# Last experts read their first weights tile by tile from memory, and the first loads move into the fourth attention's queue

## The chip, the cores and the metric

The program runs on one NeuronCore of a Trainium2 chip, in one launch. The metric is the time of the whole program on the device in microseconds, the median of the runs. TensorE's granted clock has two levels here, 1.2 and 2.4 GHz, which the profile writes as 0.50 and 1.00.

## The reference, cut to what matters

Two sequences of 1024 tokens with 256 features pass through four pairs of cross attention and a feed-forward part. The last feed-forward part is a mixture of eight experts (`m3` in the kernel), of which each token uses two:

```python
gates = jax.nn.softmax(x @ Wg + bg, axis=-1)
_, top_idx = jax.lax.top_k(gates, K)          # E = 8 experts, K = 2
g = g / jnp.maximum(jnp.sum(jnp.abs(g), axis=-1, keepdims=True), EPS)
h = jnp.einsum('btd,edh->bteh', x, W1) + b1[None, None]     # 256 -> 1024
h = jax.nn.gelu(h, approximate=False)
eo = jnp.einsum('bteh,ehd->bted', h, W2) + b2[None, None]   # 1024 -> 256
return jnp.einsum('bte,bted->btd', g, eo)
```

Everything is float32. One expert's first weights, W1, are 256 x 1024 numbers, 1 MB.

## The kernel before

The program is a row of stages. Each is an `nc.Block()` in which every engine has its own list of instructions, written out in the order in which it runs them. Engines wait for each other by semaphores inside a block, and at its end all five meet in a barrier: each drains its own pipeline and reports, GpSimd gathers the reports and releases them, and they branch into the next block. No planner or cost table sets an order here; it is the order of the code.

The fourth attention (`fourth_attention`) works on 16 tiles of 128 tokens. For each it also makes the routing: the two best experts, the place of the token among those of its expert, and two scatters of the normalized row into `m3_xbuf` in memory, issued by GpSimd (L391). When all tiles are counted, DVE works out a table in a chain of small steps, `then(...)`, which count up the semaphore `tabling`: `ahead.owner[t]` is the expert to which tile t of the last stage belongs, `ahead.at[t]` is where its rows begin in `m3_xbuf`, and `ahead.at` is the last step (L569). SP's list in this block loads the inputs and the second weights of the experts, and stores the attention's result into `out` pair by pair (L373).

The last experts (`wide_experts`) run over N = 39 tiles of 128 rows. `every_step` writes the phases of consecutive tiles into each other; TensorE's step t is:

```python
every_step(N, (0, turn), (1, up), (2, down))
```

`turn` (L2637) transposes token tile t, `up` (L2652) multiplies tile t-1 by its expert's first weights (32 matmuls), `down` (L2663) multiplies tile t-2 by the second weights (16). DVE copies the turned tile out of PSUM (L2691), ScalarE applies the GELU (L2679), DVE adds the second bias (L2719) and weights the rows (L2724), and GpSimd adds them to `out` by a scatter that waits for the landing of the one before (L2624).

First weights come in two ways. For tiles 0 to 8 (`FETCHED` is 9) SP reads the owner's number from the table into a register and loads 1 MB into one of three buffers (`load_w1`, L2594). Meanwhile it loads the weights of all eight experts into an on-chip table (`load_every_w1`, L2597). From tile 9 on DVE copies the owner's weights out of that table into one of the three buffers (`copy_w1`, L2700). Token tiles go into three buffers (`load_x`, L2604). SP's order at the start of the block is the weights of tile 0, then the waits for the scatters (L2608), then per tile: its token tile, the next tile's weights, one expert of the table.

Of the kernel before, what the change touches and what calls it, by code (L numbers as in the profile page):

```python
# [22 lines left out]
P = 128  # L23
# [177 lines left out]
class Ahead:  # L201
# [3 lines left out]
    def __init__(self, k, m, d):  # L205
# [25 lines left out]
        if m is not M0:  # L231
# [3 lines left out]
            if m is M3:  # L235
                self.b2, self.owner, self.at = s.sb("b2", [P, m.e, D]), s.sb("owner", [1, m.ntiles], I32), s.sb("at", [1, m.ntiles], I32)
                self.here = s.sb("here", [P, m.ntiles])
            if m is M2:
# [61 lines left out]
def fourth_attention(nc, k, d):  # L300
# [10 lines left out]
    with ExitStack() as ctx:  # L311
# [40 lines left out]
        with nc.Block() as block:  # L352
            @block.sync
            def _(sp):
# [43 lines left out]
            def _(dve):  # L398
# [170 lines left out]
                then(nc.vector.tensor_copy(ahead.at[:, :], ownerf[0:1, :]))  # L569

# [164 lines left out]
TOP_EPS = 1e-12  # L735

# [1822 lines left out]
def wide_experts(nc, k, m, d, r):  # L2559
# [3 lines left out]
    HC, R, N, NX, NY, NW, FETCHED = m.hidden // P, m.tile, m.ntiles, 3, 4, 3, m.e + 1  # L2563
    ahead = r.ahead
    with ExitStack() as ctx:
        s = Scope(k, ctx, m.name + "e")
        xb, xt = [s.sb(f"xb{i}", [R, WIDE_PAYLOAD]) for i in range(NX)], s.pair("xt", [P, DC, R])
        w1, h_t = [s.sb(f"w1{i}", [P, DC, m.hidden]) for i in range(NW)], s.pair("ht", [P, HC, R])
        every_w1 = s.sb("w1", [P, m.e, DC, m.hidden])
# [5 lines left out]
        x_in, w1_in, picking, found = s.sems("xin", NX), s.sems("w1in", NW), s.sem("picking"), s.sem("found")  # L2575
        every_w1_in, w1_copied = s.sem("everyw1in"), s.sem("w1copied")
# [7 lines left out]
        with nc.Block() as block:  # L2584
            @block.sync
            def _(sp):
# [3 lines left out]
                def load_w1(t):  # L2590
                    if t >= NW:
                        sp.wait_ge(made, 2 * (t - NW + 1))
                    e = owner(sp, t)
                    sp.dma_start(w1[t % NW][:, :, :], d["w1"][bass.ds(e, 1), :, :].rearrange("o (c p) f -> p (o c) f", p=P)).then_inc(w1_in[t % NW], 16)  # L2594

                def load_every_w1(e):
                    sp.dma_start(every_w1[:, e, :, :], d["w1"][e].rearrange("(c p) f -> p c f", p=P)).then_inc(every_w1_in, 16)  # L2597

                def load_x(t):
# [3 lines left out]
                    at = sp.value_load(ahead.at[0:1, t:t + 1], min_val=0, max_val=m.rows // R - 1)  # L2603
# [1205 lines left out]
```

## Time and profile before

| | |
|---|---|
| three runs | 2342.46, 2342.65, 2345.71 us |
| median | 2342.65 us |
| profiled execution, span from first to last instruction | 2341.2 us |
| TensorE matmuls busy, share of the span | 2090.4 us, 89% |
| VectorE (DVE) / ScalarE / GpSimd busy | 1155.5 / 930.8 / 652.2 us |
| mean granted TensorE clock | 0.938 |

The span is the profiled execution's own time as the profile gives it; it leaves out what lies before the first and behind the last instruction. The busy shares are averages over eight stages with different limits. Of them only the last one, from about 2032 us to the end, and the 20 us in front of it are touched by the change, so the views below are of that part. "SPq" in a row is SP's queue of instructions; the time of a DMA row there is that of issuing it, not of the transfer. "issue" is time in which the engine waited for nothing that the profile shows.

### The profile page before, as it was taken

The numbers are of one execution on the slowest core, as the hardware profiler recorded it, in microseconds if no ns is written. First come the engines' busy times: TensorE is split into PE (matmuls) and PEld (weight loads), VectorE is DVE, ScalarE is ACT, GpSimd is POOL, SyncE is SP. The second block draws the span as 40 slices with busy tenths as digits, with TensorE's granted clock in tenths as the row PEclk, the third lists the DMA queues.
The fourth block names the chain that finished last, engine by engine and source line by source line (L and its number), as shares of the span: only waits on it lengthen the run. The fifth ranks groups of instructions, "written<-read, shape, count | busy, mean of one in ns | idle before, by whom it ended". The sixth has DMA issues, their size and how long they took to land. (4 is left out here: it accounts for less than half of the span.)

```text
span 2341.2 us, 38218 instructions
## 1 busy us (share of the span) xinstructions
PE 2090.4 (89%) x12396; PEld 1569.1 (67%) x12396; DVE 1155.5 (49%) x4116; ACT 930.8 (40%) x2973; POOL 652.2 (28%) x568
## 2 busy tenths in 40 slices
PE   8996899776999989899989979979997799599998
PEld 5764488554667745467764558758886577489997
DVE  4886244365777732377763347722221465423332
ACT  3652132233666632266663125412221466133332
POOL 0377556522122210022211002222223022213332
PEclk8997799978999999899999979979998899699999
DMA  6601299875920020100000072111220801372221
GB/s 228 267 16 35 93 322 341 234 246 160 343 104 10 9 62 0 38 10 10 10 12 1 1 257 97 36 42 31 35 38 10 288 28 35 139 253 37 36 35 19
DMA packets 155370, 232.21 MB, mean 99 GB/s; under 512 B 36585, under 2 KB 123604, under 8 KB 154262
## 3 DMA queue, kind: packets, MB, share of 16 engines
q1 hardware_dynamic: 125750, 201.55, 24.7%
q0 software_dynamic: 29424, 28.21, 6.8%
q8 instruction: 103, 1.69, 0.3%
q14 instruction: 93, 0.76, 0.1%
HBM read 142.88 MB, written 101.04 MB: 104 GB/s over the span
## 5 line engine op out<-in xcount | busy, mean ns | idle before, releaser
L3058 POOL TENSOR_TENSOR la_invnorm<-la_clamped,all_minushalf 128x16 f32<-128x16 f32 x32 | 92.9, 2903 | 372.7 <-DVE la_clamped L3123 372.7
L2679 ACT ACTIVATE m3e_ht<-m3e_h_bank,m3w_b 128x128 f32<-128x128 f32 x312 | 89.1, 369 | 188.8 <-PE m3e_h_bank L2652 188.8
L3205 ACT ACTIVATE la_probs<-la_probs,la_nb,la_invnorm 128x256 f32<-128x256 f32 x256 | 150.1, 591 | 5.1 <-DVE la_nb L3145 5.1
L2652 PE MATMUL m3e_h_bank<-m3e_xt,m3e_w 128*128 128x128 f32 x1248 | 147.4, 277 | 0.0
L2624 POOL DMA_INDIRECT out<-m3e_y,m3e_dest x39 | 82.0, 2102 | 225.4 <-DVE m3e_y L2724 223.4
L2652 PEld LDWEIGHTS m3e_h_bank<-m3e_xt,m3e_w 128*128 128x128 f32 x1248 | 144.3, 194 | 0.1
L2663 PE MATMUL m3e_y_bank<-m3w_w,m3e_ht 128*128 x624 | 141.0, 379 | 0.0
L881 POOL DMA_INDIRECT m_xbuf<-m0w_rows,m0w_slots x128 | 127.8, 998 | 37.5 <-issue 36.0
L2843 ACT ACTIVATE m2e_ht<-m2e_h_bank,m2w_b 128x270 f32<-128x270 f32 x128 | 62.2, 487 | 178.7 <-PE m2e_h_bank L2808 178.6
L2783 POOL DMA_INDIRECT m_sum<-m2e_y,m2e_dest x48 | 70.2, 1463 | 199.3 <-DVE m2e_y L2891 193.8
L2663 PEld LDWEIGHTS m3e_y_bank<-m3w_w,m3e_ht 128*128 128x128 f32 x624 | 115.7, 190 | 14.1
L2435 POOL DMA_INDIRECT m_sum<-m0e_y,m0e_dest x64 | 98.9, 1545 | 82.9 <-DVE m0e_y L2544 52.8
L2808 PE MATMUL m2e_h_bank<-m2e_xt,m2w_w 128*128 128x270 f32 x512 | 121.2, 394 | 0.0
L2818 PE MATMUL m2e_y_bank<-m2e_ht,m2w_w 128*128 128x270 f32 x512 | 119.3, 391 | 0.0
L3140 DVE CUSTOM_DVE_ANT_0 la_probs<-la_score_bank,lo_shut 128x256 f32<-128x256 f32 x256 | 97.9, 420 | 33.2 <-PE la_score_bank L3282 33.2
L2808 PEld LDWEIGHTS m2e_h_bank<-m2e_xt,m2w_w 128*128 128x128 f32 x512 | 96.6, 191 | 19.0
L2818 PEld LDWEIGHTS m2e_y_bank<-m2e_ht,m2w_w 128*128 128x128 f32 x512 | 96.0, 190 | 18.3
L2691 DVE COPY m3e_xt<-m3e_turned_bank 128x256 f32<-128x256 f32 x39 | 16.6, 424 | 178.9 <-PE m3e_turned_bank L2637 178.9
L2460 PE MATMUL m0e_gu_bank<-m0e_xt,m0w_wgu 128*128 128x128 f32 x768 | 93.0, 279 | 0.0
L2460 PEld LDWEIGHTS m0e_gu_bank<-m0e_xt,m0w_wgu 128*128 128x128 f32 x768 | 90.1, 195 | 0.6 <-issue 0.6
L639 PE MATMUL a_score_bank<-a_fold,a_xnt 128*128 128x462 f32 (+1 forms) x192 | 75.8, 537 | 7.7 <-DMA a_fold<-a_dram_fold 3.9
L3402 DVE SCALAR_TENSOR_TENSOR lf_hidt<-lf_a_bank,lo_b,lf_gelu 128x512 f32<-128x512 f32 x40 | 30.0, 750 | 105.5 <-ACT lf_gelu L3464 105.3
(486 smaller groups left out, 4806.0 us busy)
## 6 DMA issues: line engine op xcount, KB each, us to landing
m0w_wgu<-in_m_gu SPq DMA_DIRECT2D x32, 768.0 KB, 10.0
m_xbuf<-all_zeros SPq DMA_DIRECT2D x38, 528.0 KB, 5.9
m3e_w<-in_m_w SPq DMA_DIRECT2D x17, 1024.0 KB, 5.0
m2w_w<-in_m_w SPq DMA_DIRECT2D x16, 1024.0 KB, 12.6
m0e_wd<-in_m_down SPq DMA_DIRECT2D x32, 384.0 KB, 11.1
m_xbuf<-all_zeros SPq DMA_DIRECT2D x16, 576.0 KB, 6.4
m0w_xb<-m_xbuf SPq DMA_DIRECT2D x32, 288.0 KB, 8.2
m_sum<-all_zeros SPq DMA_DIRECT2D x16, 512.0 KB, 7.2
```

What stands on the lines that cost most here:

```text
L881: nc.gpsimd.indirect_dma_start(k.slot_buffers[m.name][0][:, :], bass.IndirectOffsetOnAxis(ahead.slots[:, t, i:i + 1], 0), ahead.rows[t % R ...
L2435: nc.gpsimd.indirect_dma_start(sums[j][:, :], bass.IndirectOffsetOnAxis(dest[q % NY][:, i:i + 1], 0), y[q % NY][:, i, :], None, bounds_che ...
L2460: last = nc.tensor.matmul(gu_ps[u][:, i * 512 + j * P:i * 512 + (j + 1) * P], wgu[q % NG][:, i * DC + c, j * P:(j + 1) * P], xt[u][:, c, i ...
L2624: nc.gpsimd.indirect_dma_start(k.out[:, :], bass.IndirectOffsetOnAxis(dest[:, t:t + 1], 0), y[t % NY][:, :], None, bounds_check=B * S - 1, ...
L2652: last = nc.tensor.matmul(h_ps[t % 2][half][:, i * R:(i + 1) * R], w1[t % NW][:, c, f0:f0 + P], xt[t % 2][:, c, :], start=c == 0, stop=c = ...
L2663: last = nc.tensor.matmul(y_ps[t % 2][0:R, 0:D], h_t[t % 2][:, c, :], ahead.w2[:, bass.ts(e, 1), c, :].rearrange("p o f -> p (o f)"), star ...
L2679: last = nc.scalar.activation(h_t[t % 2][:, 4 * half + i, :], h_ps[t % 2][half][:, i * R:(i + 1) * R], m.act, bias=ahead.b1[:, bass.ds(e * ...
L2808: last = nc.tensor.matmul(h_ps[n % 3][:, 0:N], ahead.w1[:, h // 2, c, f * P:(f + 1) * P], xt[h % 2][:, c, :], start=c == 0, stop=c == DC - 1)
L2818: last = nc.tensor.matmul(y_ps[c][:, 0:N], ahead.w2[:, h // 2, f, c * P:(c + 1) * P], h_t[h % 2][:, f, :], start=f == 0, stop=f == HC - 1)
L3058: nc.gpsimd.tensor_tensor(inv_norm[t % 2][:, :], clamped[t % 2][:, :], k.minus_half[:, :], ALU.pow).then_inc(powered.sem, 1)
L3140: last = nc.vector.tensor_tensor_reduce(probs[u][:, hh, :], score_ps[j][:, i * 2 * P:(i + 1) * 2 * P], lo.shut[:, int(t % TB == 0), :], 1. ...
L3205: last = nc.scalar.activation(probs[u][:, hh, :], probs[u][:, hh, :], ACT.Exp, bias=nb[u][:, hh:hh + 1], scale=inv_norm[u][:, hh:hh + 1], ...
```

## The change

The on-chip table of all first weights and DVE's copies out of it are taken away. Every tile's first weights are loaded from memory into one of five buffers (three before), and there are four token buffers (three before). Three buffers of each kind, and the semaphores of all, now belong to `Ahead`, so that they exist during the fourth attention. There SP, behind its stores, waits for the table (17 steps, `TABLE_STEPS`), asks for tile 0's first weights, waits for the scatters, asks for token tiles 0 to 2 and for the first weights of tiles 1 and 2. In the last block SP goes on with tile 3. ScalarE runs one small activation with the GELU ahead of its loop. The computation is the same.

```diff
             if m is M3:
+                self.w1 = [s.sb(f"w1{i}", [P, DC, m.hidden]) for i in range(EARLY)]
+                self.xb = [s.sb(f"xb{i}", [m.tile, WIDE_PAYLOAD]) for i in range(EARLY)]
+                self.w1_in, self.x_in = s.lasting_sems("w1in", 5), s.lasting_sems("xin", 4)
+    def load_owned_w1(self, sp, t):
+        n = len(self.w1_in)
+        e = sp.value_load(self.owner[0:1, t:t + 1], min_val=0, max_val=self.m.e - 1)
+        sp.dma_start(self.w1[t % n][:, :, :], self.d["w1"][bass.ds(e, 1), :, :].rearrange("o (c p) f -> p (o c) f", p=P)).then_inc(self.w1_in[t % n], 16)
+    def load_tile(self, sp, t):
+        n, rows = len(self.x_in), self.m.tile
+        at = sp.value_load(self.at[0:1, t:t + 1], min_val=0, max_val=self.m.rows // rows - 1)
+        sp.dma_start(self.xb[t % n][:, :], self.xbuf[bass.ts(at, rows), :]).then_inc(self.x_in[t % n], 16)
...
 # fourth_attention, SP, behind the stores of the result
+                sp.wait_ge(tabling, TABLE_STEPS)
+                ahead.load_owned_w1(sp, 0)
+                for i, sem in enumerate(scattered):
+                    sp.wait_ge(sem, 16 * K * len(range(i, T, R)))
+                for t in range(EARLY):
+                    ahead.load_tile(sp, t)
+                for t in range(1, EARLY):
+                    ahead.load_owned_w1(sp, t)
...
+TABLE_STEPS = 17
+EARLY = 3
...
 # wide_experts
-    HC, R, N, NX, NY, NW, FETCHED = m.hidden // P, m.tile, m.ntiles, 3, 4, 3, m.e + 1
+    HC, R, N, NX, NY, NW = m.hidden // P, m.tile, m.ntiles, len(ahead.x_in), 4, len(ahead.w1_in)
...
-                load_w1(0)
-                for i, sem in enumerate(ahead.scattered):
-                    sp.wait_ge(sem, 16 * m.top * len(range(i, T, len(ahead.scattered))))
-                for t in range(N):
-                    load_x(t)
-                    if t + 1 < FETCHED:
-                        load_w1(t + 1)
-                    if t < m.e:
-                        load_every_w1(t)
+                for t in range(EARLY, N):
+                    if t >= NX:
+                        sp.wait_ge(turned, t - NX + 1)
+                        sp.wait_ge(found, 2 * (t - NX + 1))
+                    ahead.load_tile(sp, t)
+                    if t >= NW:
+                        sp.wait_ge(made, 2 * (t - NW + 1))
+                    ahead.load_owned_w1(sp, t)
...
             def _(act):
                 act.wait_ge(ahead.weights_in, 16 * ahead.weights_n)
+                nc.scalar.activation(first[:, :], ahead.b1[:, 0:1], m.act)
...
-                every_step(N, (0, copy_w1), (0, copy_x), (0, pick), (3, add_b2), (0, weigh), (3, weigh_y))
+                every_step(N, (0, copy_x), (0, pick), (3, add_b2), (0, weigh), (3, weigh_y))
```

Where SP's instructions stand. Its list at the end of the fourth attention and the start of the last block, before; `m3e_w10` is weight buffer 0, `m3e_xb0` token buffer 0, `m3e_w1` the table of all experts, and the two branches are the end of the block and the start of the next:

```order
L373 DMA out<-all_x 128x2x256 x8
L352 UNCONDITIONAL_BRANCH
L2585 UNCONDITIONAL_BRANCH
L2588 ISA
L2582 TENSOR_LOAD m3w_owner
L2582 ISA x2
L2594 ISA
L2594 DMA m3e_w10<-in_m3_w1 128x2x1024
L2603 TENSOR_LOAD m3w_at
L2603 ISA x2
L2604 ISA
L2604 DMA m3e_xb0<-m3_xbuf 128x264
```

All loads of the experts stand behind the barrier. Now, at the same place (buffers of `Ahead` are named `m3w_`):

```order
L387 DMA out<-all_x 128x2x256 x8
L262 TENSOR_LOAD m3w_owner
L262 ISA x2
L263 ISA
L263 DMA m3w_w10<-in_m3_w1 128x2x1024
L267 TENSOR_LOAD m3w_at
L267 ISA x2
L268 ISA
L268 DMA m3w_xb0<-m3_xbuf 128x264
L267 TENSOR_LOAD m3w_at
L267 ISA x2
L268 ISA
```

The weights of tile 0 and the token tiles moved ahead of the barrier. What stands at the block's end now, with the last two weight loads:

```order
L268 DMA m3w_xb2<-m3_xbuf 128x264
L262 TENSOR_LOAD m3w_owner
L262 ISA x2
L263 ISA
L263 DMA m3w_w11<-in_m3_w1 128x2x1024
L262 TENSOR_LOAD m3w_owner
L262 ISA x2
L263 ISA
L263 DMA m3w_w12<-in_m3_w1 128x2x1024
L366 UNCONDITIONAL_BRANCH
L2610 UNCONDITIONAL_BRANCH
```

SP reaches the barrier behind five loads, where before it reached it behind its last store.

## Rows read from the trace of the kernel before

**Rows 1.** Chain that ended last, two of its longest pieces: start us, us, what

```profile
2037.43 6.57 DMA m3e_xb<-m_xbuf
...
2073.71 9.00 DMA m3e_xb<-m_xbuf
```

**Rows 2.** Windows, core 0: stretch, its us, engines' busy time, PEclk, DMA share, GB/s

```profile
2036.00:2044.00 8.00, 0.66 (x2) 0.29 (x2) 0.74 (x4) 0.00 (x0) 0.00 (x0) 0.50 1.03 412
...
2060.00:2098.00 38.00, 36.88 (x253) 33.98 (x254) 7.14 (x30) 11.43 (x40) 7.78 (x5) 1.00 0.91 297
...
2105.20:2322.40 217.20, 217.20 (x1500) 203.42 (x1499) 78.46 (x209) 68.61 (x240) 67.28 (x30) 1.00 0.22 34
```

**Rows 3.** Timeline 2050 to 2345: first products of tiles 1, 7, 37

```profile
2050.01 3.74 PE L2652 MATMUL m3e_h_bank<-m3e_xt,m3e_w 128*128 128x128 f32 x32
...
2097.97 3.74 PE L2652 MATMUL m3e_h_bank<-m3e_xt,m3e_w 128*128 128x128 f32 x32
...
2315.40 3.74 PE L2652 MATMUL m3e_h_bank<-m3e_xt,m3e_w 128*128 128x128 f32 x32
```

**Rows 4.** Timeline 2026 to 2050: start us, us, engine, line, tiles, [idle before]

```profile
2027.41 0.43 DVE L569 CAST m3w_at<-a_ownerf 1x39 int32<-1x39 f32 x1
...
2038.64 0.66 PE L2637 MATMUL m3e_turned_bank<-all_ident,m3e_xb 128*128 128x128 f32 x2 [15.87 <-DMA m3e_xb<-m_xbuf]
...
2039.40 0.42 DVE L2691 COPY m3e_xt<-m3e_turned_bank 128x256 f32<-128x256 f32 x1 [11.57 <-PE m3e_turned_bank L2637]
...
2044.05 0.69 PE L2637 MATMUL m3e_turned_bank<-all_ident,m3e_xb 128*128 128x128 f32 x2 [4.75 <-DMA m3e_xb<-m_xbuf]
...
2044.53 5.42 PE L2652 MATMUL m3e_h_bank<-m3e_xt,m3e_w 128*128 128x128 f32 x32
```

**Rows 5.** SP's queue, timeline 2000 to 2110

```profile
2011.18 0.37 SPq L373 DMA_DIRECT2D out<-all_x  x1
2033.30 0.40 SPq L2594 DMA_DIRECT2D m3e_w<-in_m_w  x1
2034.65 0.36 SPq L2604 DMA_DIRECT2D m3e_xb<-m_xbuf  x1
...
2036.21 0.47 SPq L2597 DMA_DIRECT2D m3e_w<-in_m_w  x1
2037.43 0.35 SPq L2604 DMA_DIRECT2D m3e_xb<-m_xbuf  x1
2038.55 0.38 SPq L2594 DMA_DIRECT2D m3e_w<-in_m_w  x1
```

**Rows 6.** Groups by line, 2105.2 to 2322.4

```profile
L2700 DVE COPY m3e_w<-m3e_w 128x2048 f32 x29 | 35.6, 1227 | 11.6 <-PE m3e_h_bank L2652 11.2 <-issue 0.4
```

**Rows 7.** Tile m3e_w, 2033 to 2042: first weights, issue to landing

```profile
DMA to landing us min/median/max: 4.9/4.9/4.9
```

**Rows 8.** Chain 2015 to 2033: SP's first register load for the first weights

```profile
2032.29 0.49 SPq L2582
```

**Rows 9.** Tile a_slots, 2018 to 2032: the last row scatters and their landing

```profile
L391 POOL DMA_INDIRECT m_xbuf<-a_rows,a_slots x8: 973/974/976, 2018.6 to 2028.1; - x8
...
DMA to landing us min/median/max: 2.4/2.4/3.0
```

**Rows 10.** Line L352, the barrier behind the fourth attention: durations ns, starts us

```profile
L352 SPq DRAIN  x1: 123/123/123, 2011.6 to 2011.6; - x1
...
L352 POOLq DRAIN  x1: 7552/7552/7552, 2024.4 to 2024.4; - x1
...
L352 PEldq EVENT_SEMAPHORE  x1: 51/51/51, 2032.1 to 2032.1; - x1
```

**Rows 11.** Page, part 6: store of the attention's result, issue to landing

```profile
out<-all_x SPq DMA_DIRECT2D x8, 256.0 KB, 2.2
```

**Rows 12.** Timeline around the first weight products: ScalarE's table load

```profile
2048.26 1.28 ACT L2679 ACT_TABLE_LOAD   x1 [27.00 <-PE m3e_h_bank L2652]
```

**Rows 13.** Tile out, 2055 to 2100: the adding scatters' landing

```profile
DMA to landing us min/median/max: 3.9/4.1/6.2
```

More of the change, by code:

```diff
@@ L569, in _ @@
                 then(nc.vector.tensor_copy(ahead.at[:, :], ownerf[0:1, :]))
+                assert step == TABLE_STEPS
             @block.scalar
@@ L2559, in wide_experts @@
 def wide_experts(nc, k, m, d, r):
-    HC, R, N, NX, NY, NW, FETCHED = m.hidden // P, m.tile, m.ntiles, 3, 4, 3, m.e + 1
     ahead = r.ahead
+    HC, R, N, NX, NY, NW = m.hidden // P, m.tile, m.ntiles, len(ahead.x_in), 4, len(ahead.w1_in)
     with ExitStack() as ctx:
         s = Scope(k, ctx, m.name + "e")
-        xb, xt = [s.sb(f"xb{i}", [R, WIDE_PAYLOAD]) for i in range(NX)], s.pair("xt", [P, DC, R])
-        w1, h_t = [s.sb(f"w1{i}", [P, DC, m.hidden]) for i in range(NW)], s.pair("ht", [P, HC, R])
-        every_w1 = s.sb("w1", [P, m.e, DC, m.hidden])
+        ahead.xb += [s.sb(f"xb{i}", [R, WIDE_PAYLOAD]) for i in range(EARLY, NX)]
+        ahead.w1 += [s.sb(f"w1{i}", [P, DC, m.hidden]) for i in range(EARLY, NW)]
+        xb, xt, w1, h_t = ahead.xb, s.pair("xt", [P, DC, R]), ahead.w1, s.pair("ht", [P, HC, R])
+        first = s.sb("first", [P, 1])
         y = [s.sb(f"y{i}", [R, D]) for i in range(NY)]
@@ L2574, in wide_experts @@
         h_ps = [[s.bank(f"h{u}{half}") for half in range(2)] for u in range(2)]
-        x_in, w1_in, picking, found = s.sems("xin", NX), s.sems("w1in", NW), s.sem("picking"), s.sem("found")
-        every_w1_in, w1_copied = s.sem("everyw1in"), s.sem("w1copied")
+        x_in, w1_in, picking, found = ahead.x_in, ahead.w1_in, s.sem("picking"), s.sem("found")
         turned, copied, made, acted = (s.sem(n) for n in ("turned", "copied", "made", "acted"))
@@ L2602, in load_x @@
                         sp.wait_ge(found, 2 * (t - NX + 1))
-                    at = sp.value_load(ahead.at[0:1, t:t + 1], min_val=0, max_val=m.rows // R - 1)
-                    sp.dma_start(xb[t % NX][:, :], r.xbuf[bass.ts(at, R), :]).then_inc(x_in[t % NX], 16)
-                load_w1(0)
-                for i, sem in enumerate(ahead.scattered):
-                    sp.wait_ge(sem, 16 * m.top * len(range(i, T, len(ahead.scattered))))
-                for t in range(N):
-                    load_x(t)
-                    if t + 1 < FETCHED:
-                        load_w1(t + 1)
-                    if t < m.e:
-                        load_every_w1(t)
+                    ahead.load_tile(sp, t)
+                    if t >= NW:
+                        sp.wait_ge(made, 2 * (t - NW + 1))
+                    ahead.load_owned_w1(sp, t)
             @block.gpsimd
```

23 lines of the change are left out of this document (2 added, 21 removed).

## Prediction

> **What bounds the kernel now.** Everything the diff touches lies behind 2011 us, so I read the end of the run only. First the chain that ended last [rows 1]: from 2037 us it runs through the last experts, and its only long pieces that are not TensorE's are transfers of a token tile, four of them, the first 6.57 us and the third 9.00 us. Then the windows [rows 2]: from 2105 to 2322 us TensorE is busy for all of 217.20 us at the full granted clock while the DMA moves 34 GB/s; from 2060 to 2098 it is busy 36.88 of 38 us while the DMA moves 297 GB/s; from 2036 to 2044 it is busy 0.66 of 8 us while the DMA is full, at 412 GB/s. So two different limits share this stage: TensorE for the long part, transfers for its first 60 us. Only the second can be won back here, and the reader should keep the two apart, since a share over the whole stage would hide the second.
>
> How much that is comes out of the first products of the tiles [rows 3]. From tile 7 to tile 37 they stand 217.43 us apart, 7.248 us a tile. From tile 1 to tile 7 there are 47.96 us where six periods are 43.49: **4.47 us** are lost there, in waits for token tiles (3, 6 and 8) whose transfers queue behind 2 MB of weights per tile. Ahead of tile 1 stands the start [rows 4]: the first turn at 2038.64, the second only at 2044.05 (it waited 4.75 us for token tile 1), and the first product at 2044.53. SP's queue [rows 5] says why: token tile 1 is issued at 2037.43, behind three loads of 1 MB.
>
> **The change part by part.**
>
> *Steady tiles.* DVE's copy of first weights goes: 1.23 us a tile [rows 6]. DVE is not what TensorE waits for in the window with 217.20 of 217.20 us busy [rows 2], so it is worth nothing. In its place 1 MB a tile comes from memory: 1.05 MB in 7.248 us is 145 GB/s, with the 34 GB/s of now 179 GB/s, less than the 297 GB/s under which tiles kept their period wherever their token tile was there [rows 2]. A tile's weights are asked for when the product five tiles ahead is done, some 29 us before they are needed; they land 4.9 us after issue [rows 7]. SP spends about 2.3 us a tile on both loads (below), of 7.25. Worth 0; the last tiles and the end behind them stay as they are.
>
> *First tiles.* The eight loads of the whole table go, so 1 MB a tile is asked for in place of 2 MB, and there are four token buffers in place of three, each asked for some four tiles ahead. By the same comparison of rates I take all of the lost 4.47 us back. Bounds: 0 (the waits stay) and 4.47 (nothing more is lost than that). I take **4.5**: the wait needs the queue in front of the token tile, and that queue is halved.
>
> *Start.* This is a sum along SP's queue, since the barrier behind the fourth attention now ends when SP has issued five loads in it, and every engine waits for it.
> - The table of owners is complete at 2027.84 [rows 4]. SP then loads the register and issues the first weights: from 2032.29 [rows 8] to 2033.70 [rows 5] this took 1.41 us, so it is done at 2029.3. It hides under the wait for the scatters.
> - The last scatter of rows starts at 2028.1 and scatters land 2.4 us after issue, 3.0 at most [rows 9]: SP passes at 2030.6, at worst 2031.1. What is queued behind this wait is the three token tiles, the two weights, and the barrier.
> - Token tile 0 with its two waits took from 2033.70 to 2035.01, 1.31 us. Token tile 1 took from 2036.68 to 2037.78, 1.10; weights from there to 2038.93, 1.15 [rows 5]. So 1.31 + 2 x 1.10 + 2 x 1.15 = 5.81 us, and SP is through at 2036.4.
> - Branch and drain: in before SP's last store ended at 2011.55 and its drain at 2011.73 [rows 5, 10], 0.18 us. That store lands 2.2 us after issue [rows 11], so the drain did not wait for it. The release: GpSimd's drain ended at 2031.95, the others went on past 2032.1 [rows 10], 0.15 to 0.2 us. GpSimd's own drain is hidden then. Together TensorE goes on at 2036.8 and turns tile 0 at 2036.85, in place of 2038.64: **1.8 us** earlier.
> - By then token tiles 0 to 2 are there. The first product needs the turn and DVE's copy, 0.76 + 0.42 us in [rows 4], and about 0.1: 1.3 us behind the turn, where it was 5.89 us: **4.6 us**. First product at 2038.15, not 2044.53.
> - The second weights are issued near 2034.8, land after 4.9 us [rows 7] and about 1 us for three token tiles ahead of them: 2040.7; tile 1 needs them near 2043.6. The third, issued at 2035.9 behind 1 MB (2.55 us at 412 GB/s), are there by 2043.4 and needed near 2050.8. No new wait.
> - The clock is at half (0.50) in the window of the first turns [rows 2]; TensorE now begins after a pause a little shorter. The first product took 5.42 us [rows 4], part of it at the half clock. All of it at full would be 3.74 [rows 3], all of it at half 7.5: at most 1.7 us less or 2.1 more. I take no difference, since in both kernels a long pause lies ahead of it.
> - ScalarE's table load, 1.28 us [rows 12], now comes before the products. It stood under tile 1's product before, so nothing goes or comes.
>
> Sum: 1.8 + 4.6 + 4.5 = 10.9 us. The profiled execution has a span of 2341.2 us and the median of the three runs is 2342.65, 1.45 more, which I leave as it is: 2342.65 - 10.9 = **2331.7 us**.
>
> **A rule against it.** In the trace SP had its first register load running at 2032.29, some 0.2 us behind the release [rows 8, 10]: for SP the branch cost nothing one can see. For TensorE the trace cannot say, since after the release it waited until 2038.5 for a token tile anyway. The Trainium skill (Runtime: NRT & Kernel Launch, section Instruction fetch mechanics) says that a taken branch to a target outside the fetched window stalls the engine until a DMA has brought the target page. By that page the new start would have a fetch in the open, right where the queues are filled with weights; by SP's row it has none. The sum goes by SP's row; the other is the first rival.
>
> **Rivals.**
> 1. *TensorE starts late after the barrier* (code, or a tile that isn't there yet). For: up to 6.4 us between 2032.1 and 2038.5 were hidden in before. Against: SP's row. Each microsecond costs one. A short transfer, 2.2 us [rows 11], gives 2333.9; one that lands like the weights, 4.9 us [rows 7], gives 2336.6. Chance 0.10.
> 2. *SP's drain waits for the weights it has asked for.* Then the barrier ends at 2043.4 + 0.2, the turn comes at 2043.7 (5.1 late), the first product at 2045.0 (0.5 late), and only the 4.5 us of the first tiles are left: 2338.7. For: GpSimd's drain did last until 2031.95 [rows 10], past its last scatter. Against: SP's own drain of 0.12 us behind a store in flight. Chance 0.07.
> 3. *Slower: the adding scatters into the result fall behind.* Each waits for the landing of the one before. They landed after 4.1 us, at most 6.2, under 297 GB/s [rows 13]. If bursts of 1 MB a tile lifted this past 7.25 us, GpSimd would set the period, and it outweighs the gain of 10.9 by another 4.7 from 7.25 + 15.6/31 = 7.75 us on. At 8.0 us: 31 x 0.75 = 23 us, 2355. Against: the traffic is lower than in the stretch that shows 4.1. Chance 0.04.
> 4. *The change does less than it says*: the first tiles still wait as they did, because SP's new order puts a token tile behind a wait for a product. Then only the start is won: 2336.2. Against: the product waited for is four tiles back. Chance 0.05.
>
> The forecast holds 0.70 with a range of its own from 2329.0 (clock 1.7 better, 1 us of slack in SP's sum) to 2334.0 (clock 2.1 worse). The 0.04 left over are a start that is late for several reasons and ends near no change.
>
> **How the numbers follow.** A measurement of this kernel tells 0.2%, 4.7 us, from no change; the three runs of before lie 3.2 us apart. Faster: the forecast (0.70), rivals 1 and 4 (0.15): 0.85. Same: rival 2 and half of what is left, 0.09. Slower: rival 3 and the rest, 0.06. Range: down to 2328.5, 0.5 below the forecast's own for the scatter of the runs, and up to 2338.0, which takes in rivals 1 and 4 and leaves out rivals 2 and 3.
>
> **What would show it.** First turn near 2036.9 and first product near 2038.2, with no wait for a token tile between them; first products 7.25 us apart from tile 1 on; SP's last load before the barrier issued near 2036; the chain behind it TensorE alone; DMA some 180 GB/s; the scatters' landing under 6.2 us. A first product past 2040 says that the start was late; gaps of more than 7.3 us between products say that weights or scatters now bound. If scatters land late because 1 MB starts beside them, SP's whole sum moves with them.

## The result and the profile after

Seven runs of each kernel: the changed kernel takes 2336.31 us in the median (2335.42 to 2340.91), the kernel before 2345.71 us (2342.46 to 2349.65). The ratio is 0.9973, 95% interval [0.9962, 0.9984], so it is faster by 6.3 us, between 3.8 and 8.9. This ratio on record is not the quotient of the two medians, which lie 9.4 us apart; single runs of the kernel before lie up to 7.2 us apart, and the profiled executions differ by 6.8. The prediction's sum, 10.9 us less (a ratio of 0.9953), lies outside the interval. The profiled execution has a span of 2334.4 us, 6.8 us under the 2341.2 of before, at a mean granted clock of 0.935.

The chain that ended last, its first pieces behind the barrier (start us, us, what), is now TensorE's alone and holds no transfer of a token tile, where [rows 1] had four:

```profile
2040.14 0.67 PE m3e_turned_bank L2645 x2
...
2041.39 6.17 PE m3e_h_bank L2657 x32
...
2047.78 3.57 PE m3e_h_bank L2657 x32
```

The windows (busy time of each engine, PEclk, DMA share, GB/s; columns of [rows 2]) show the same: 38.00 of 38 us busy in the stretch where it was 36.88, at 182 GB/s in place of 297, and 157 GB/s in the long part, in place of 34, without a loss:

```profile
2060.00:2098.00 38.00, 38.00 (x260) 35.49 (x259) 7.15 (x30) 11.45 (x40) 7.74 (x5) 1.00 0.69 182
...
2105.20:2322.40 217.20, 217.20 (x1500) 203.41 (x1499) 42.30 (x176) 68.60 (x240) 46.34 (x30) 1.00 0.57 157
```

The last first weights are asked for at 2284.0; up to there the rate is 181 GB/s:

```profile
2105.20:2284.00 178.80, 178.80 (x1241) 167.55 (x1240) 35.81 (x150) 56.62 (x199) 38.61 (x25) 1.00 0.65 181
```

The first products of tiles 1 and 7 in the timeline stand 43.48 us apart, six periods of 7.25; before it was 47.96 [rows 3]:

```profile
2047.62 3.74 PE L2657 MATMUL m3e_h_bank<-m3e_xt,m3w_w 128*128 128x128 f32 x32
...
2091.10 3.74 PE L2657 MATMUL m3e_h_bank<-m3e_xt,m3w_w 128*128 128x128 f32 x32
```

What the forecast missed is in the timeline of the start (compare [rows 4] and [rows 5]). The table's last step, GpSimd's last scatter, SP's loads and TensorE's first work:

```profile
2027.55 0.16 DVE L591 CAST m3w_at<-a_ownerf 1x39 int32<-1x39 f32 x1
2028.38 0.97 POOL L413 DMA_INDIRECT m_xbuf<-a_rows,a_slots  x1 [0.31 <-issue]
2040.14 1.09 PE L2645 MATMUL m3e_turned_bank<-all_ident,m3w_xb 128*128 128x128 f32 x4 [17.17 <-PEq L366]
2041.39 6.17 PE L2657 MATMUL m3e_h_bank<-m3e_xt,m3w_w 128*128 128x128 f32 x32 [0.16 <-DVE m3e_xt L2697]
```

```profile
2011.96 0.37 SPq L387 DMA_DIRECT2D out<-all_x  x1
2028.74 0.42 SPq L263 DMA_DIRECT2D m3w_w<-in_m_w  x1
2034.65 2.58 SPq L268 DMA_DIRECT2D m3w_xb<-m_xbuf  x3
2038.00 1.55 SPq L263 DMA_DIRECT2D m3w_w<-in_m_w  x2
```

SP asks for the first weights at 2028.74 and for token tile 0 only at 2034.65. What it waits for in between is in the rows of tile a_slots (the scatters that read it), minimum, median and maximum from issue to landing, which were 2.4, 2.4 and 3.0 [rows 9]:

```profile
DMA to landing us min/median/max: 2.4/4.0/5.5
```

The row holds two landings, those of the last two scatters. The last one, issued at 2028.38, landed 5.5 us later, at 2033.88. The DMA views (queue, packets, MB, share of the engines) show where its 48 packets were. In the kernel before, issued at 2028.14, all of them moved from 2029.6 to 2030.3, with nothing of another queue beside them:

```profile
q0 software_dynamic: 48, 0.14, 52.5%
```

In the changed kernel the weights' first 8 packets (q1) move from 2029.7 on, and from 2030.4 to 2032.5 all that moves is the weights':

```profile
q1 hardware_dynamic: 171, 0.70, 82.3%
```

The scatter's 48 packets (q0) come behind these, in the same stretch as the rest of the weights'. The view of 2031.5 to 2034:

```profile
q1 hardware_dynamic: 195, 0.73, 71.5%
q0 software_dynamic: 48, 0.14, 13.5%
```

Behind it the sum runs as forecast. The barrier's rows (line L366): SP's drain takes 0.124 us with three loads in flight, TensorE is released at 2039.9, and its first turn starts 0.2 us later.

```profile
L366 SPq DRAIN  x1: 124/124/124, 2039.6 to 2039.6; - x1
...
L366 PEldq EVENT_SEMAPHORE  x1: 51/51/51, 2039.9 to 2039.9; - x1
```

Last, the first product: 6.17 us, and 6.23 from its start to that of tile 1's, where before it was 5.42 and 5.48 [rows 3, 4]. Windows on it: the granted clock is at 0.50 (1.2 GHz) up to 2046.2 and at 1.00 behind it, with TensorE busy in both.

```profile
2041.40:2046.20 4.80, 4.80 (x22) 4.80 (x23) 0.90 (x7) 0.94 (x5) 0.00 (x0) 0.50 1.04 418
2046.40:2048.00 1.60, 1.60 (x17) 1.60 (x16) 0.18 (x1) 0.36 (x3) 0.00 (x0) 1.00 1.02 398
```

In the kernel before the same product began 3.14 us later and ran at 0.50 up to 2048.0 only, 3.5 us of it.

### The profile page after: what moved, and what is told of

Its sections match the earlier page's. It is cut to its first block and busy times, and to the rows that moved or that the text cites. A ratio compares the mean times of both kernels' runs of the same rounds, so it can differ in the third digit from the quotient of the medians.

```text
span 2334.4 us, 38241 instructions
## 1 busy us (share of the span) xinstructions
PE 2092.7 (90%) x12396; PEld 1571.0 (67%) x12396; DVE 1118.7 (48%) x4086; ACT 931.0 (40%) x2974; POOL 629.3 (27%) x568
## 5 line engine op out<-in xcount | busy, mean ns | idle before, releaser
L2632 POOL DMA_INDIRECT out<-m3e_y,m3e_dest x39 | 60.3, 1546 | 239.9 <-DVE m3e_y L2720 237.9
L2697 DVE COPY m3e_xt<-m3e_turned_bank 128x256 f32<-128x256 f32 x39 | 16.6, 424 | 220.7 <-PE m3e_turned_bank L2645 220.7
L2657 PE MATMUL m3e_h_bank<-m3e_xt,m3w_w 128*128 128x128 f32 x768 | 92.1, 279 | 0.2 <-DVE m3e_xt L2697 0.2
L2657 PEld LDWEIGHTS m3e_h_bank<-m3e_xt,m3w_w 128*128 128x128 f32 x768 | 90.0, 196 | 0.6 <-DVE m3e_xt L2697 0.6
L3490 PE MATMUL lf_g_bank<-lf_zt,lo_w 128*128 128x512 f32 x160 | 79.6, 622 | 1.9 <-issue 1.9
## 6 DMA issues: line engine op xcount, KB each, us to landing
m2w_w<-in_m_w SPq DMA_DIRECT2D x16, 1024.0 KB, 12.3
m0e_wd<-in_m_down SPq DMA_DIRECT2D x32, 384.0 KB, 11.1
```

What stands on the lines that cost most here:

```text
L2657: last = nc.tensor.matmul(h_ps[t % 2][half][:, i * R:(i + 1) * R], w1[t % NW][:, c, f0:f0 + P], xt[t % 2][:, c, :], start=c == 0, stop=c = ...
L3490: last = nc.tensor.matmul(ps[:, :], w1[:, dc, i, :], z_t[g % 2][:, dc, :], start=dc == 0, stop=dc == DC - 1)
```

## The experiments

The fourth attention itself ends up to 10 us earlier or later from run to run (the table's last step starts between 2025.1 and 2035.1 us), so single runs are compared from there: that step's start is 0, and the last column is the span less that start. All columns are us, read from the timelines, and good to about 0.1. The landing is that of the slowest scatter issued from 2024 us on (the 3.0 in [rows 9] belongs to an earlier one); the trace of e5 records none.

| kernel | step at | first weights asked | token tile 0 asked | slowest scatter landing | first turn | first product | second product | to the end |
|---|---|---|---|---|---|---|---|---|
| before | 2027.4 | 5.9 | 7.2 | 2.4 | 11.2 | 17.1 | 22.6 | 313.8 |
| changed | 2027.5 | 1.2 | 7.1 | 5.5 | 12.6 | 13.8 | 20.1 | 306.8 |
| e1 | 2031.8 | 7.8 | 4.4 | 2.4 | 11.1 | 12.9 | 18.9 | 305.6 |
| e2 | 2032.9 | 1.5 | 4.0 | 2.5 | 10.3 | 11.5 | 16.6 | 303.3 |
| e3 | 2025.9 | 1.2 | 5.5 | 3.9 | 11.0 | 12.2 | 18.5 | 305.2 |
| e4 | 2035.1 | 6.1 | 7.5 | 2.4 | 11.6 | 15.3 | 20.2 | 306.9 |
| e5 | 2027.2 | 1.2 | 7.4 | not recorded | 12.9 | 14.2 | 19.7 | 306.4 |
| e6 | 2031.1 | 1.2 | 7.2 | 5.5 | 12.7 | 13.9 | 19.4 | 306.2 |
| f1 | 2025.1 | 4.6 | 3.5 | 2.4 | 5.8 | 11.1 | 17.0 | 303.7 |
| f2 | 2029.8 | 1.2 | 4.9 | 3.9 | 7.6 | 8.8 | 14.3 | 301.0 |
| g1 | 2030.9 | 1.2 | 4.9 | 3.9 | 8.3 | 9.6 | 14.6 | 301.4 |
| g2 | 2031.7 | 2.5 | 3.5 | 2.4 | 7.9 | 9.2 | 14.4 | 301.1 |
| g3 | 2026.0 | 1.2 | 4.9 | 3.9 | 8.0 | 9.3 | 15.4 | 302.1 |
| g4 | 2032.4 | 6.1 | 7.5 | 2.5 | 11.4 | 14.8 | 19.7 | 306.4 |

From the second product to the end it is 286.7 or 286.8 us in every row but before's, which has 291.2: that is the first tiles' 4.5. Everything else is decided ahead of the second product, and the rows differ there by up to 5.9 us. How well the last column repeats is seen where two rows have the same order of loads at the start: changed, e5 and e6 have 306.8, 306.4 and 306.2, e4 and g4 306.9 and 306.4, f2 and g1 301.0 and 301.4. Differences under 0.7 us tell nothing.

**e1, the first weights behind the scatters and the token tiles.**

```diff
-                ahead.load_owned_w1(sp, 0)
                 for i, sem in enumerate(scattered):
...
                 for t in range(EARLY):
                     ahead.load_tile(sp, t)
-                for t in range(1, EARLY):
+                for t in range(EARLY):
                     ahead.load_owned_w1(sp, t)
```

> The changed kernel, with tile 0's first weights asked for behind the scatters' wait and the three token tiles, so that no bulk load runs beside the last scatter. Theory Q (the last scatter's data wait behind the 1 MB of weights in the DMA queues): the last scatter lands 2.4 to 3.0 us after its issue as in the kernel before, not 5.5, and SP issues token tile 0 near 2031.3 instead of 2034.65. Then three token tiles and three weight loads follow, 1.31 + 2.2 + 1.41 + 2.3 us, and the barrier ends near 2038; tile 0's weights, issued near 2034.6, land near 2039.5, so the first product starts near 2039.7 instead of 2041.4: span about 2333. Rival W (SP passes late for another reason, such as the place of the wait itself): landing stays near 5.5, SP passes at 2033.9, the first product is later than 2042 and the span about 2336.

One run, 2339.17 us beside 2345.32. The scatters land as in the kernel before:

```profile
DMA to landing us min/median/max: 2.4/2.4/2.4
```

Token tile 0 is asked for 2.7 us sooner. Only 1.2 us of it reach the end, since SP has one more load of weights to issue ahead of the barrier, and the first product waits 0.74 us for weights asked for so late. That the weights asked for ahead of SP's wait are what delays the scatters is shown, here and in e4, f1 and g4: wherever no weights are asked for ahead of it, the landing is 2.4 or 2.5 us.

**e2, two tiles' weights ahead of the wait for the scatters.**

```diff
-                ahead.load_owned_w1(sp, 0)
+                for t in range(2):
+                    ahead.load_owned_w1(sp, t)
...
-                for t in range(1, EARLY):
+                for t in range(2, EARLY):
```

> The changed kernel with the first weights of tiles 0 and 1 (2 MB) asked for ahead of the scatters' wait: the suspected cost doubled. Theory Q in its form 'first come, first served by whole transfer, or shared bandwidth': the last scatter lands about 2.5 us later still, 8 us after its issue, SP issues token tile 0 near 2037.2. Theory Q in its form 'the queues take turns, but only between large pieces': the scatter is ready while tile 0's weights run and goes before tile 1's weights, so its landing stays near 5.5 us and token tile 0 is issued near 2034.7 as in the changed kernel. Rival W: nothing moves in the landing either, but then e1 moves nothing too. SP has one load less behind the wait, so by the second form the barrier ends 1.15 us earlier than in the changed kernel, 2038.7.

One run, 2338.04 us beside 2345.32. With twice the bytes asked for ahead of the wait the scatters were not later, but on time, which neither form of the expectation had:

```profile
DMA to landing us min/median/max: 2.4/2.5/2.5
```

What differs at the scatter is the order. In this run SP asked 0.73 us behind GpSimd's last scatter (at 1.45 and 0.72 from the table's step); in the changed kernel it was 0.36 us. The edit didn't do that: the table's last step, for which SP waits, took 0.42 us in this run and 0.16 in the changed kernel's. In the kernel before, scatter packets begin to move some 1.5 us behind their issue, and in the changed kernel the weights' first ones 1.1 us behind theirs. With 0.36 us between the issues the weights are first, with 0.73 the scatter is: from 2035.1 to 2035.9, 1.5 us behind its issue, all its packets move here, and the weights' first 16 begin only towards their end:

```profile
q1 hardware_dynamic: 16, 0.07, 78.2%
q0 software_dynamic: 48, 0.14, 57.8%
```

So bytes that are queued behind a scatter cost it nothing here. What 2 MB ahead of it would cost, this run can't say. Token tile 0, now behind 2 MB, was waited for until 10.3, and still the end came 3.5 us sooner.

**e3, the first weights in four transfers of 256 KB**, each a quarter of the hidden units and each counted by the same semaphore.

```diff
-                ahead.load_owned_w1(sp, 0)
+                ahead.load_owned_w1_parts(sp, 0, 4)
...
-                    pe.wait_ge(w1_in[t % NW], 16 * (t // NW + 1))
+                    pe.wait_ge(w1_in[t % NW], 16 * (t // NW + 1 + (3 if t % NW == 0 else 0)))
```

> The changed kernel with tile 0's first weights asked for in four loads of 256 KB (a quarter of the columns each) in place of one of 1 MB, same bytes, same place. By 'turns between large pieces' the last scatter waits for a quarter at most (0.65 us at 412 GB/s): it lands 2.4 to 3.7 us after its issue, SP issues token tile 0 near 2031.5 to 2032 and the barrier ends near 2037, span about 2332. By shared bandwidth alone (bytes count, pieces do not) or by first come, first served it lands as in the changed kernel, near 5.5 us, and the span stays near 2334. Three further issues on SP, about 0.4 us each, lie under the wait.

One run, 2332.91 us beside 2345.32. The same bytes, asked for at the same 1.2, but a scatter that now stands behind a part of them:

```profile
DMA to landing us min/median/max: 2.4/3.2/3.9
```

It lands 1.6 us sooner, and token tile 0, the first turn and the end move by the same 1.6. Ahead of the scatter's first packet, 3.3 us behind the table's step, 0.17 MB of weights had moved (view 2028.0 to 2029.1), where it was some 0.7 MB in the changed kernel. Whether the smaller pieces do it or their later issue, spread over 1.7 us, isn't separated here; f2, g1 and g3, with the same four parts, land after 3.9 us too.

```profile
q1 hardware_dynamic: 164, 0.17, 77.0%
```

**e4, all loads behind the barrier**, so that of the change only the table's removal, the further buffers and the small activation are left; the lines with a plus stand in wide_experts.

```diff
-                ahead.load_owned_w1(sp, 0)
-                for i, sem in enumerate(scattered):
-                    sp.wait_ge(sem, 16 * K * len(range(i, T, R)))
-                for t in range(EARLY):
-                    ahead.load_tile(sp, t)
-                for t in range(1, EARLY):
-                    ahead.load_owned_w1(sp, t)
...
+                ahead.load_owned_w1(sp, 0)
+                for i, sem in enumerate(ahead.scattered):
+                    sp.wait_ge(sem, 16 * m.top * len(range(i, T, len(ahead.scattered))))
+                ahead.load_tile(sp, 0)
+                for t in range(1, EARLY):
+                    ahead.load_owned_w1(sp, t)
+                    ahead.load_tile(sp, t)
                 for t in range(EARLY, N):
```

> One part alone: no on-chip table, five weight buffers and four token buffers, but nothing is asked for in the fourth attention's queue; SP's order behind the barrier is that of the kernel before without the table's loads. It prices the two halves of the change. The term of the first tiles (4.5 us) should stay whole: first products 7.25 us apart from tile 1 on. Of the start: barrier end near 2032.1, token tile 0 turned near 2038.5 as before, token tile 1 issued behind one load of 1 MB and not two, so turned near 2041 and not 2044; first product near 2041.5. If so the span is about 2334 to 2335, the same as with the early loads, and the early loads as written bring next to nothing.

One run, 2343.82 us beside 2345.32, but its table came 7.6 us later than the changed kernel's; from the table it ends at 306.9, where the changed kernel has 306.8. Its first product is 1.4 us later and 1.3 us shorter. That is why it was timed again as g4.

**e5, the first weights behind GpSimd's last issue.**

```diff
-                ahead.load_owned_w1(sp, 0)
+                e = sp.value_load(ahead.owner[0:1, 0:1], min_val=0, max_val=E - 1)
+                sp.wait_ge(all_issued, 1)
                 sp.dma_start(ahead.w1[0][:, :, :], ...)
...
                 every_step(T, (-1, power), (4, power_m), (8, scatter))
+                pool.sem_inc(all_issued, 1)
```

> The changed kernel, with one wait added: SP has the owner of tile 0 in a register, and issues its 1 MB of first weights only when GpSimd has issued the last scatter (a semaphore that GpSimd counts up behind it), some 0.7 us later than in the changed kernel. All times here are counted from the table's last step, since the end of the attention before it lay up to 9 us apart in the runs so far. Theory R (a race at the DMA queues: a scatter whose data come to the queues before the weights' lands in 2.4 us, one that comes after them lands about 3 us later): the last scatter lands in 2.4 to 2.6 us although 1 MB is asked for before it has landed, token tile 0 is issued about 4.0 us behind the table where the changed kernel shows 7.1, and the barrier ends near 9.3 and not 12.3. If plain sharing of bandwidth between both were the cause, the landing would stay well above 3 us. Rival W (the wait passes late for a reason that has nothing to do with the weights) expects 7.1 again.

One run, 2335.38 us beside 2342.22. The edit did not move what it was to move: the first weights were asked for at 1.20, 0.34 us behind the last scatter, as in the changed kernel (0.36), and token tile 0 was asked for as late, at 7.4. The trace records no landing of these scatters, but their packets: from 2030.0 to 2032.3 only the weights' move, and the last scatter's 48 behind them, from 2032.3 to 2033.7.

```profile
q0 software_dynamic: 48, 0.14, 24.1%
```

So this run is the changed kernel's start once more (and e6 is a third), not the test that it was meant to be, and g2 was made to put a real gap there.

**e6, without ScalarE's first activation.**

```diff
-                nc.scalar.activation(first[:, :], ahead.b1[:, 0:1], m.act)
```

> The changed kernel without ScalarE's small activation ahead of its loop, so that the table load comes with tile 0's first GELU again. All theories: the load of 1.28 us lies under tile 1's product as in the kernel before, TensorE's products of tiles 1 and 2 start 7.25 us apart, and the time from the table's last step to the end stays at 306.8 us within 1 us, apart from the landing of the last scatter, which may fall either way by the race. If the activation were worth something, the second-weight product of tile 0 would start later, behind ScalarE.

One run, 2339.07 us beside 2342.22. From the table 306.1, 0.7 less than the changed kernel, and all of it lies between the first and the second product (5.5 us against 6.2), where the clock rose 6.2 us behind the first turn in one and 4.7 in the other. The table load shows up later, under a product as in [rows 12], and nothing waits for it:

```profile
2048.82 1.28 ACT L2683 ACT_TABLE_LOAD   x1 [23.69 <-PE m3e_h_bank L2656]
```

The activation is worth nothing measurable, as forecast.

**f1, SP's registers read ahead of the wait, two token tiles and the first weights behind it, all else behind the barrier**, and **f2, the same with the first weights in four parts ahead of the wait.** The diff is f2's; the last three lines stand in wide_experts, and TensorE's wait for the first weights counts the four parts as in e3. f1 has the load of the first weights last in its block and in one part.

```diff
                 sp.wait_ge(tabling, TABLE_STEPS)
-                ahead.load_owned_w1(sp, 0)
+                first_owner = ahead.find_owner(sp, 0)
+                ahead.load_first_w1(sp, first_owner, 4)
+                places = [ahead.find_tile(sp, t) for t in range(2)]
                 for i, sem in enumerate(scattered):
                     sp.wait_ge(sem, 16 * K * len(range(i, T, R)))
-                for t in range(EARLY):
-                    ahead.load_tile(sp, t)
-                for t in range(1, EARLY):
-                    ahead.load_owned_w1(sp, t)
+                for t in range(2):
+                    ahead.load_found(sp, t, places[t])
...
+                ahead.load_owned_w1(sp, 1)
+                ahead.load_tile(sp, 2)
+                ahead.load_owned_w1(sp, 2)
```

> A version built on the finding. In the fourth attention SP loads the owner of tile 0 and the places of token tiles 0 and 1 into registers ahead of the scatters' wait; behind it come only token tile 0, token tile 1 and tile 0's weights (1 MB in one load); all other loads stand behind the barrier. Counted from the table's last step: the last scatter lands near 3.3, three issues of about 0.45 us follow, the barrier ends near 5.2, the turn starts near 6, the weights issued near 4.2 land near 9.1, and the first product starts near 9.2 where the changed kernel shows 13.8. The end comes near 302.3 instead of 306.8. By a rival under which the barrier must wait for something that isn't SP (GpSimd's own drain, until 4.5 to 5 in the kernel before) nothing changes, since that lies below 5.2 too; by rival W the scatter passes at 6.4 and all is 3 us later.

> As f1, but tile 0's weights are asked for ahead of the scatters' wait, in four loads of 256 KB. If short pieces bound the delay of the last scatter (it landed after 3.9 us with such pieces, after 5.5 with one load of 1 MB), SP passes near 4.8 from the table's last step, the barrier ends near 6.3, token tile 1 lands near 7.5, and the first product starts near 8.4: 0.7 us ahead of f1, end near 301.6. If the scatter is delayed more than 2.5 us, f1 is the better of the two.

f1 took 2330.65 us and f2 2332.59, beside 2342.22, one run each. Both shorten SP's list ahead of the barrier, which opens at 5.3 (f1) and 6.2 (f2) in place of 12.3. f1 turns tile 0 at 5.8, earliest of all, and then waits 4.16 us for the first weights (its first product comes at 11.1, where 9.2 was expected), which landed 6.4 us after issue with the second megabyte asked for 1.7 us behind them:

```profile
2030.87 1.17 PE L2662 MATMUL m3e_turned_bank<-all_ident,m3w_xb 128*128 128x128 f32 x4 [10.32 <-DMA m3w_xb<-m_xbuf]
...
2036.20 5.83 PE L2674 MATMUL m3e_h_bank<-m3e_xt,m3w_w 128*128 128x128 f32 x32 [4.16 <-DMA m3w_w<-in_m_w]
```

f2 has no such wait and ends 5.8 us sooner than the changed kernel from the table, and 2.7 sooner than f1; the whole times stand the other way because f1's table came 4.6 us earlier.

**g1 to g4, timed in five rounds on one chip**, beside 18 runs of the kernel before (median 2343.61, 2339.75 to 2354.16). g1 is f2 again and g4 is e4 again. g2 is f2 with the first weights in one part, behind the three register loads:

```diff
                 first_owner = ahead.find_owner(sp, 0)
-                ahead.load_first_w1(sp, first_owner, 4)
                 places = [ahead.find_tile(sp, t) for t in range(2)]
+                ahead.load_first_w1(sp, first_owner, 1)
```

g3 is f2 with work for TensorE behind its last product of the fourth attention:

```diff
+                pe.wait_ge(recopied, T)
+                for i in range(60):
+                    nc.tensor.transpose(x_ps[:, i % DC * P:(i % DC + 1) * P], rows[(T - 1) % R][:, 0:P], k.ident[:, :])
```

> The same kernel as f2_parts_early (first weights in four transfers behind the table, registers of the first two tiles read before the wait for the scatters, all else behind the barrier), now timed in rounds. From the table's last step it ended 5.8 us sooner than the changed kernel (301.0 against 306.8). If that is the arrangement and not the single run, the median should stand 5 to 7 us under the changed kernel's 2336.3, at 2329.5 to 2331.5, a ratio of 0.993 to 0.995 to before. If the distance from the table is chance, or is given back later, it stays at the changed kernel's 0.997.

> As g1, but the first weights go in one transfer of 1 MB, and SP reads its three registers (the owner, the places of the first two tiles) ahead of it, so that the transfer is asked for at about 2.0 to 2.5 us behind the table's last step, 1.2 to 1.6 us behind the last scatter in place of the 0.36 us of the changed kernel. Theory A (the scatter is late because the megabyte's packets are queued ahead of its own): the scatter has its packets queued first, lands in 2.4 to 2.6 us, tile 0 is asked for at 3.4 to 3.6 us, the first weights land at about 7 us, and the first product starts at 7.3 to 8.3 us (8.8 in f2, 13.8 in the changed kernel); end 299.8 to 301 us from the table. Rival B (any megabyte that runs beside the scatters takes their share of the DMA engines, whichever was asked for first): the scatter lands at 4 us or later, tile 0 is asked for at 4.9 us or later, and the first product comes no sooner than f2's 8.8 us.

> As g1, with 60 transposes of TensorE into a bank that nobody reads any more, at the end of its list in the fourth attention; they compute nothing and no output hangs on them. They fill about 10 us of its idle time behind the table. If the first product is slow only because TensorE's granted clock rises 3 to 6 us after it begins work, the clock is at 2.4 GHz when tile 0 is turned or soon after, the first product takes 4.2 to 4.7 us in place of f2's 5.5, and the end comes 1 to 1.8 us sooner from the table than in g1. Rivals: the clock falls back in the gap between the transposes and the first turn, and nothing is gained; or TensorE comes to the barrier later than SP because the transposes run at the low clock (60 x 0.32 = 19 us would reach 8 us past the barrier's 6.2 and cost several us).

> The same kernel as e4_all_behind_barrier: no table of first weights, but all first weights and token tiles asked for behind the barrier. From the table's last step it ended within 0.2 us of the changed kernel. If asking early as the change does it brings nothing, the median is within 1.5 us of the changed kernel's 2336.3 and the ratio to before 0.996 to 0.998; if it does bring its cover of a queue's start, this one is 3 us or more slower, at 0.9985 or above.

| kernel | median us | ratio to before | 95% interval |
|---|---|---|---|
| g1 | 2332.18 | 0.9946 | [0.9925, 0.9966] |
| g2 | 2331.18 | 0.9941 | [0.9920, 0.9962] |
| g3 | 2329.43 | 0.9933 | [0.9911, 0.9954] |
| g4 | 2338.17 | 0.9971 | [0.9957, 0.9985] |

By the median g1 misses what was expected of it (2329.5 to 2331.5) by 0.7 us, and by the ratio (0.993 to 0.995) it is inside. g1 and g2 are faster than g4, timed beside them, by 6.0 and 7.0 us.

In g2 a whole megabyte is asked for ahead of SP's wait, but 1.66 us behind the last scatter, and every scatter lands on time:

```profile
DMA to landing us min/median/max: 2.4/2.4/2.4
```

This is what theory A expects, but it doesn't settle rival B, for no megabyte ran beside the scatter here. All its packets had moved from 2034.0 to 2034.7 (first line), and the weights' came only behind them (second line, to 2038.7, with those of the token tiles):

```profile
q0 software_dynamic: 48, 0.14, 53.4%
q1 hardware_dynamic: 341, 1.12, 80.0%
```

What stands against rival B, an even sharing of the engines from the start, is the changed kernel's own view: of the scatter's 48 packets not one moved beside the weights' 171 from 2030.4 to 2032.5.

SP's queue in g2, to compare with the changed kernel's above (the table's last step starts at 2031.70):

```profile
2034.20 0.41 SPq L277 DMA_DIRECT2D m3w_w<-in_m_w  x1
2035.15 0.89 SPq L269 DMA_DIRECT2D m3w_xb<-m_xbuf  x2
2037.48 0.39 SPq L263 DMA_DIRECT2D m3w_w<-in_m_w  x1
```

Token tile 0 is asked for at 3.45, as theory A has it. The product came at 9.2, not at the 7.3 to 8.3 that I expected: now the tile itself waits behind the megabyte and comes 4.3 us after its issue (the first turn, at 7.9, waited for it). So what is gained at the scatter is partly paid at the tile, and g1 and g2 can't be told apart. SP's list is no longer alone in holding the barrier, either: GpSimd's drain ends at 2036.3, SP's at 2036.2.

```profile
L380 POOLq DRAIN  x1: 7556/7556/7556, 2028.8 to 2028.8; - x1
```

g4 against the changed kernel: 0.9971 and 0.9973, each beside its own runs of the kernel before (the ratio is as expected; the median, 2338.17, is 1.9 us above the changed kernel's, where 1.5 was allowed). Both intervals are 5 us wide or more; from the table the profiles say 306.4 and 306.9 (g4, e4) against 306.8. Asking in the fourth attention's queue, in the order of the diff, brings nothing that these runs can tell, and the whole measured gain is there without it. It is not that nothing moves: the first product begins 0.9 and 1.4 us sooner in the changed kernel than in g4 and e4, but it runs longer at the half clock, 6.17 us against 4.85 and 4.86, and by the second product the lead is gone.

g3: the windows show TensorE at work on the 60 transposes, idle, and at the first turn and product (PEclk is the third number from the end):

```profile
2026.30:2030.40 4.10, 4.10 (x38) 3.88 (x36) 0.00 (x0) 0.00 (x0) 1.19 (x2) 1.00 0.61 177
2030.50:2032.90 2.40, 0.00 (x0) 0.00 (x0) 0.00 (x0) 0.62 (x1) 0.00 (x0) 1.00 0.93 279
2033.20:2039.80 6.60, 5.67 (x25) 5.30 (x26) 1.39 (x8) 1.22 (x5) 0.00 (x0) 0.50 0.89 318
```

The transposes bring the full clock, and it is gone again after the pause, just ahead of the first turn at 2033.97: the first of the rivals named for it. The first product is no shorter than in g1 (6.06 against 5.01 us), and the end is 0.7 us later from the table. Its lower median is inside the intervals of g1 and g2, and no gain is shown.

## Why the prediction was right in its sign and wrong in its size

- *Steady tiles*, 0: right. 217.20 of 217.20 us busy. The forecast of 179 GB/s holds while weights are loaded (181, up to 2284); the 157 of the whole stretch takes in its last 38 us, when no more weights are asked for.
- *First tiles*, 4.5: right, 4.48 (47.96 less 43.48), and 4.5 again in each of the thirteen rows of the table that carry it.
- *Start*, 6.4 (1.8 + 4.6): wrong, 3.1 measured (2044.53 less 2041.39). **The step that failed** is "SP passes at 2030.6, at worst 2031.1". It took the landing of a scatter, 2.4 to 3.0 us, from a kernel in which nothing else moved at that time, and the very edit put 1 MB beside it. The landing was 5.5 us and SP passed at 2033.9: 3.3 us, 3.1 of them in the landing. e1 and g2 take the megabyte's packets from ahead of the scatter's in two ways, and the landing is 2.4 us again; with it in parts (e3) it is 3.9. The prediction ended on this very mechanism ("SP's whole sum moves with them") and gave it no price: the row for one was at hand, 1 MB at 412 GB/s is 2.5 us.
- The rest of *Start*, from SP's passing to the first product, was forecast as 7.55 us and took 7.5 (2033.9 to 2041.39).
- The clock, "I take no difference": 0.75 us worse, within its bounds of -1.7 and +2.1. The first product began 3.1 us sooner and the clock rose only 1.8 us sooner, so that more of the first product ran at half.
- Together 10.9 - 3.3 - 0.75 = 6.85, where the spans differ by 6.8 and the ratio gives 6.3.
- The median, 2336.31 us, lies inside the predicted range of 2328.5 to 2338.0, and that is in part luck. The room above 2334.0 was given for rivals 1 and 4, and neither came. What came is the mechanism of its closing sentence, which had neither a price nor a chance.
- ScalarE's table load, nothing: right (e6).
- Rival 1, TensorE late behind the barrier: no. It turned 0.2 us behind its release, so the stall on a taken branch that the Trainium skill describes (Runtime: NRT & Kernel Launch, section Instruction fetch mechanics) isn't seen at this place, for TensorE either. Rival 2, SP's drain: no, 0.124 us. Rival 3, the adding scatters: no, they landed in 2.7 to 4.9 us. Rival 4, waits of the first tiles: no.

What stays open: that the order of the packets decides is shown at three gaps between the issues (0.36, 0.73 and 1.66 us), and the last two stand in kernels that differ in more than the gap. Where between 0.36 and 0.73 us it turns is not known, nor whether every run of the changed kernel falls on the late side: three traces do (changed, e5, e6), and e2's longer table step, 0.42 us, was enough for the other. What more than 1 MB ahead of the scatter costs was not run. Why the clock rises 2.3 us behind the start of the first product in one run and 5.0 us in another was not settled, and no kernel was found whose first product runs at the full clock throughout.

## What to carry to other kernels

A wait's price read from a trace holds for the traffic of that trace. When an edit starts a large load just ahead of such a wait, price the wait with the load's transfer in front (here 3.1 us for 1 MB, 1.5 for the same in four parts), and ask whose packets move first. A load that is asked for early is worth only what the next thing in line makes of it: here SP's list ahead of a barrier decided, and reading registers during the wait and keeping only two token tiles and one tile's weights ahead of the barrier took another 5.7 us off (g2 against the changed kernel, from the table's last step). And when an edit has two halves, run each alone: the half that looked like the clever one brought nothing measurable here.

## What the runs showed of the hardware

- A scatter of rows that GpSimd issued 0.36 us ahead of SP's load of 1 MB landed in 5.5 us in place of 2.4; with 256 KB parts in 3.9; with 0.73 or 1.66 us between them in 2.4 to 2.5. The scatter's packets began to move 1.5 us behind its issue, the load's 1.1 us behind its own, so of two issues 0.36 us apart the later one had its packets first. For 2.1 us none of the scatter's moved beside the load's.
- With DVE's copies gone, GpSimd's adding scatters took 1.55 us of its time each, by the page (mean of 39, 1546 ns), where they took 2.10 in the kernel before. There each of the 30 that had a copy (L2700) running beside it for 0.85 us took 2.25 to 2.28 us, and each of the 9 that had none 1.54 to 1.57, in the same kernel. Two of them, with and without:

```profile
2303.53 2.27 POOL L2624 DMA_INDIRECT out<-m3e_y,m3e_dest  x1 [4.97 <-DVE m3e_y L2724]
...
2318.37 1.54 POOL L2624 DMA_INDIRECT out<-m3e_y,m3e_dest  x1 [5.33 <-DVE m3e_y L2724]
```

- GpSimd's drain at the barrier (7.6 us before, 10.6 in the changed kernel) ended 1.3 to 1.4 us behind the landing of its last scatter in both, and in f1, f2, g1 and g2. SP's, with its loads in flight, took 0.12 to 0.13 us.
- The full granted clock, reached during 60 transposes of g3, was still there at 2032.9 and gone from 2033.2 on, with TensorE idle since 2030.4; it came back at 2039.9, 5.9 us after the first turn. In all the kernels it rose 2.3 to 5.0 us behind the start of the first product.
